# An expert router whose prefix over tiles, first tiles and two choices are computed another way

**Profile.** The page is one execution under the profiler, slowest core; times in us unless marked ns, Lnnn a source line. Parts: engine busy times, 40 slices in busy tenths (PEclk is TensorE's granted clock), DMA queues, the critical chain, the costliest instruction groups (busy, mean ns, idle before and its releaser), DMA issues. The chain is left out here.

```text
span 469.9 us, 8352 instructions
## 1 busy us (share of the span) xinstructions
PE 357.3 (76%) x2606; PEld 261.6 (56%) x2607; DVE 320.6 (68%) x708; ACT 208.4 (44%) x388; POOL 152.6 (32%) x163
## 2 busy tenths in 40 slices
PE   0998054879999758645668777999899989999920
PEld 0998042545555557324445546777677767777720
DVE  2746998757879774678887863766666656666615
ACT  1242142755544625634356343555555545555400
POOL 7280020225675550044546970111212221122110
PEclk9999667999999886758889997999999999999975
DMA  7960039033555640033142021111111111110026
GB/s 231 390 157 1 0 86 273 13 107 74 161 157 162 187 134 0 1 119 108 60 145 96 2 98 40 34 41 41 39 41 42 41 37 34 39 39 28 19 64 187
DMA packets 30139, 41.42 MB, mean 88 GB/s; under 512 B 4202, under 2 KB 22458, under 8 KB 30106
## 3 DMA queue, kind: packets, MB, share of 16 engines
q1 hardware_dynamic: 27898, 35.99, 26.0%
q0 software_dynamic: 2208, 4.99, 3.1%
HBM read 31.65 MB, written 9.32 MB: 87 GB/s over the span
## 5 line engine op out<-in xcount | busy, mean ns | idle before, releaser
L1137 PE MATMUL ps<-slots,front 128*128 (+5 forms) x1536 | 236.2, 306 | 16.4 <-DVE slots L844 6.4
L1137 PEld LDWEIGHTS ps<-slots,front 128*128 128x128 f16 (+1 forms) x1536 | 145.9, 104 | 71.0 <-issue 19.9
L1051 DVE TENSOR_TENSOR front<-front 128x384 f16<-128x384 f32 x72 | 43.6, 606 | 48.1 <-ACT front L686 48.1
L498 POOL TENSOR_TENSOR slots<-stage,slots 128x768 f16<-128x768 f32 (+1 forms) x27 | 51.5, 1907 | 42.4 <-ACT slots L573 40.6
L686 ACT ACTIVATE front<-front 128x384 f16<-128x384 f32 x72 | 37.6, 522 | 57.4 <-DVE front L1045 56.1
L680 ACT ACTIVATE front<-ps 128x384 f32<-128x384 f32 x72 | 35.0, 486 | 63.0 <-PE ps L1137 61.5
L497 POOL TENSOR_TENSOR slots<-stage,slots 64x768 f16<-64x768 f32 x18 | 29.7, 1651 | 94.4 <-ACT slots L571 94.0
L1343 PE MATMUL ps<-id,front 128*128 128x128 f16 x432 | 36.8, 222 | 25.2 <-DVE front L1051 20.8
L1037 DVE TENSOR_SCALAR front<-ps 128x384 f32<-128x384 f32 x72 | 39.8, 553 | 19.1 <-PE ps L1137 18.8
L537 POOL DMA_INDIRECT y_rows<-front,y_at x26 | 25.2, 968 | 74.3 <-DVE front L1066 74.3
L1343 PEld LDWEIGHTS ps<-id,front 128*128 128x128 f16 x432 | 28.2, 99 | 37.4 <-DVE front L1051 25.5
(11 more groups left out here) (198 smaller groups left out, 437.8 us busy)
## 6 DMA issues: line engine op xcount, KB each, us to landing
stage<-in_w SPq DMA_DIRECT2D x18, 384.0 KB, 3.4
stage<-in_w SPq DMA_DIRECT2D x36, 192.0 KB, 4.0
stage<-in_w SPq DMA_DIRECT2D x9, 576.0 KB
slots<-in_xtok SPq DMA_DIRECT2D x10, 384.0 KB, 6.9
x_rows<-slots SPq DMA_DIRECT2D x1, 3341.0 KB, 15.9
front<-x_rows SPq DMA_DIRECT2D x26, 128.5 KB, 2.1
slots<-y_rows SPq DMA_DIRECT2D x8, 192.0 KB, 4.2
out<-h_tok SPq DMA_DIRECT2D x8, 96.0 KB
```

Source lines behind the costliest of these rows:

```text
L498: pool.tensor_tensor(w[:, 1, :], stage[:, r, 0:n], w[:, 0, :], ALU.subtract).then_inc(lo_split, 1)
L1051: dve.tensor_tensor(hhl[:, hh, 1, :], hid[:, hh, :], hhl[:, hh, 0, :], ALU.subtract).then_inc(lo_done, 1)
L1137: return pe.matmul(o, lhsT, rhs, start=first, stop=last, skip_group_check=True)
```

**Old kernel.**

- time, median of 3 runs: 474.13 us (472.17 to 478.05)
- the profiled execution: 471.98 us, span 469.9 us
- mean granted TensorE clock: 0.905 of full speed
- TensorE products: 357.3 us busy (76%), 2606 instructions
- VectorE: 320.6 us busy (68%), 708 instructions
- ScalarE: 208.4 us busy (44%)
- GpSimd: 152.6 us busy (32%)
- the shared tiles and the router: about 189 to 281 us from the span's start
- the routed tiles: about 285 to 452 us

**Computes.**

```python
scores = jnp.sqrt(jax.nn.softplus(flat @ gate_w))
routed_scores = scores + gate_bias
_, indices = jax.lax.top_k(routed_scores, K)                 # K = 2
weights = jnp.take_along_axis(scores, indices, axis=1)
weights = weights / jnp.clip(weights.sum(axis=-1, keepdims=True), 1e-06)
combine = jnp.zeros((N, E)).at[jnp.arange(N)[:, None], indices].add(weights)   # E = 8
y = _expert(flat, w1s, w2s, w3s)                             # the shared expert
gate_h = jnp.minimum(jnp.einsum('td,edi->eti', flat, w1), LIMIT)
up_h = jnp.clip(jnp.einsum('td,edi->eti', flat, w3), -LIMIT, LIMIT)
out_e = jnp.einsum('eti,eid->etd', jax.nn.silu(gate_h) * up_h, w2)
return y + jnp.einsum('etd,te->td', out_e, combine)
```

**Modification.** The sum over the tiles moves to TensorE: the product of the choices by the upper triangle is followed, in the same accumulation, by nine products by ones, each over the choices of fewer tiles and shifted by one tile more, so that PSUM holds the count of all earlier tokens; ten products of 8 columns by ones add up the totals per expert. The running sum over experts takes three shifted adds over a zero-padded row instead of eight adds of one column. Both choices are handled in one operation of 160 elements where there was one of 80 for each. The pieces also move forward within the loop: first tiles behind half tile (1, 0), slots behind (1, 1), places behind (2, 1), weights behind (3, 1).

```diff
--- before.py
+++ after.py
@@ -168,10 +168,9 @@
         gr = sb("gr", [P, 4, TILES])
         tab = sb("tab", [P, NTAB])
         upper_sb = sb("upper_sb", [P, P])
-        run = sb("run", [P, TILES + 1, E])
-        tiles_of = sb("tiles_of", [P, E])
-        first_tile = sb("first_tile", [P, E + 1])
-        counts = sb("counts", [P, 2, TILES * E])
+        cum = sb("cum", [P, 4, 2 * E])
+        first_tile = cum[:, 3, E - 1:2 * E]
+        counts = sb("counts", [P, (TILES + 1) * E])
         scratch = sb("scratch", [P, ROUTED * E])
         wk = sb("wk", [P, TOPK, TILES])
         slot_f = sb("slot_f", [P, TOPK, TILES])
@@ -976,39 +975,37 @@
 
             def chosen():
 
-                real = tab[:, T_REAL:T_REAL + TILES].rearrange("p (t a) -> p t a", a=1).to_broadcast([P, TILES, E])
-                for k in range(TOPK):
-                    link(dve.tensor_tensor(v3(10 + k), v3(10 + k), real, ALU.mult))
+                real = tab[:, T_REAL:T_REAL + TILES].rearrange("p (k t a) -> p k t a", k=1, a=1).to_broadcast([P, TOPK, TILES, E])
+                both = G[:, 10:12, :].rearrange("p k (t e) -> p k t e", e=E)
+                link(dve.tensor_tensor(both, both, real, ALU.mult))
                 dve.tensor_tensor(G[:, 12, :], G[:, 10, :], G[:, 11, :], ALU.add).then_inc(chosen_ready, 1)
 
             def copy_counts():
                 dve.wait_ge(counts_ready, 1)
-                dve.tensor_copy(counts[:, :, :], ps[:, 7, 0:2 * TILES * E].rearrange("p (k n) -> p k n", k=2)).then_inc(counts_copied, 1)
+                dve.tensor_copy(counts[:, :], ps[:, 7, 0:(TILES + 1) * E]).then_inc(counts_copied, 1)
                 dve.wait_ge(counts_copied, 1)
 
-            def sum_counts():
-
-                link(dve.memset(run[:, 0, :], 0.0))
-                for t in range(TILES):
-                    link(dve.tensor_tensor(run[:, t + 1, :], run[:, t, :], counts[:, 1, t * E:(t + 1) * E], ALU.add))
-
             def first_tiles():
+
+                link(dve.memset(cum[:, :, :], 0.0))
                 sc = scratch[:, 0:E * TILES].rearrange("p (e k) -> p e k", e=E)
-                link(dve.tensor_tensor(sc, run[:, TILES, :].rearrange("p (e a) -> p e a", a=1).to_broadcast([P, E, TILES]),
+                link(dve.tensor_tensor(sc, counts[:, TILES * E:].rearrange("p (e a) -> p e a", a=1).to_broadcast([P, E, TILES]),
                                        tab[:, T_FULL:T_FULL + TILES].rearrange("p (a k) -> p a k", a=1).to_broadcast([P, E, TILES]), ALU.is_gt))
-                link(dve.tensor_reduce(tiles_of[:, :], sc, AX.X, ALU.add))
-                link(dve.memset(first_tile[:, 0:1], 0.0))
-                for e in range(E):
-                    link(dve.tensor_tensor(first_tile[:, e + 1:e + 2], first_tile[:, e:e + 1], tiles_of[:, e:e + 1], ALU.add))
+                link(dve.tensor_reduce(cum[:, 0, E:], sc, AX.X, ALU.add))
+                for i in range(3):
+                    link(dve.tensor_tensor(cum[:, i + 1, E:], cum[:, i, E:], cum[:, i, E - (1 << i):2 * E - (1 << i)], ALU.add))
+
+            def each_choice(dst, of):
+
+                two = G[:, 6:8, :]
+                link(dve.tensor_tensor(two, G[:, 10:12, :], G[:, of:of + 1, :].to_broadcast([P, TOPK, TILES * E]), ALU.mult))
+                link(dve.tensor_reduce(dst, two.rearrange("p k (t e) -> p k t e", e=E), AX.X, ALU.add))
 
             def token_slots():
 
-                link(dve.tensor_tensor(G[:, 8, :], counts[:, 0, :], run[:, 0:TILES, :].rearrange("p t e -> p (t e)"), ALU.add))
-                link(dve.tensor_scalar(gr[:, 0, 0:E], first_tile[:, 0:E], float(P), None, ALU.mult))
-                link(dve.tensor_tensor(v3(8), v3(8), gr[:, 0, 0:E].rearrange("p (a e) -> p a e", a=1).to_broadcast([P, TILES, E]), ALU.add))
-                for k in range(TOPK):
-                    link(dve.tensor_tensor(G[:, 9, :], G[:, 8, :], G[:, 10 + k, :], ALU.mult))
-                    link(dve.tensor_reduce(slot_f[:, k, :], v3(9), AX.X, ALU.add))
+                link(dve.scalar_tensor_tensor(out=v3(8), in0=first_tile[:, 0:E].rearrange("p (a e) -> p a e", a=1).to_broadcast([P, TILES, E]),
+                                              scalar=float(P), in1=counts[:, 0:TILES * E].rearrange("p (t e) -> p t e", e=E), op0=ALU.mult, op1=ALU.add))
+                each_choice(slot_f[:, :, :], 8)
                 dve.tensor_copy(slot_i[:, :, :], slot_f[:, :, :]).then_inc(slots_ready, 1)
 
             def tile_places():
@@ -1023,14 +1020,11 @@
 
             def token_weights():
 
-                for k in range(TOPK):
-                    link(dve.tensor_tensor(G[:, 8, :], G[:, 10 + k, :], G[:, 5, :], ALU.mult))
-                    link(dve.tensor_reduce(wk[:, k, :], v3(8), AX.X, ALU.add))
+                each_choice(wk[:, :, :], 5)
                 link(dve.tensor_tensor(gr[:, 2, :], wk[:, 0, :], wk[:, 1, :], ALU.add))
                 link(dve.tensor_scalar(gr[:, 2, :], gr[:, 2, :], 1e-6, None, ALU.max))
                 link(dve.reciprocal(gr[:, 3, :], gr[:, 2, :]))
-                for k in range(TOPK):
-                    link(dve.tensor_tensor(wk[:, k, :], wk[:, k, :], gr[:, 3, :], ALU.mult))
+                link(dve.tensor_tensor(wk[:, :, :], wk[:, :, :], gr[:, 3:4, :].to_broadcast([P, TOPK, TILES]), ALU.mult))
 
             def clip(s, hh):
                 dve.wait_ge(up_done, 2 * s + hh + 1)
@@ -1079,15 +1073,12 @@
                     chosen()
                 elif (s, hh) == (1, 0):
                     copy_counts()
+                    first_tiles()
                 elif (s, hh) == (1, 1):
-                    sum_counts()
-                elif (s, hh) == (2, 0):
-                    first_tiles()
+                    token_slots()
                 elif (s, hh) == (2, 1):
-                    token_slots()
+                    tile_places()
                 elif (s, hh) == (3, 1):
-                    tile_places()
-                elif (s, hh) == (4, 1):
                     token_weights()
 
             for s in range(TILES):
@@ -1314,8 +1305,12 @@
 
                 pe.wait_ge(chosen_ready, 1)
                 n8 = TILES * E
-                mm(ps[:, 7, 0:n8], upper_sb[:, :], gs[:, 12, :], True, True)
-                mm(ps[:, 7, n8:2 * n8], ones[:, :], gs[:, 12, :], True, True).then_inc(counts_ready, 1)
+                mm(ps[:, 7, 0:n8], upper_sb[:, :], gs[:, 12, :], True, False)
+                for d in range(1, TILES):
+                    mm(ps[:, 7, d * E:n8], ones[:, :], gs[:, 12, 0:n8 - d * E], False, d == TILES - 1)
+                for t in range(TILES):
+                    last = mm(ps[:, 7, n8:n8 + E], ones[:, :], gs[:, 12, t * E:(t + 1) * E], t == 0, t == TILES - 1)
+                last.then_inc(counts_ready, 1)
 
             def turn_x(s, rows):
                 at_least(pe, x_copied, s)
```

**Predicted.** VectorE was taken to bound the kernel where the change acts, delaying ScalarE's split before the scatters; 7.0 us saved and 4.3 lost gave 2.7 us earlier, 471.5 us, range 467.5 to 476.

**Effect.** New time over old: 1.0072, so slower.

The changed kernel takes 477.73 us (median of 12 runs, 472.64 to 482.21) against 473.38 us (median of 12 runs, 470.64 to 478.29) of the kernel before. The ratio is 1.0072, 95% interval 1.004 to 1.0103: slower by 0.7%, 1.9 to 4.9 us. Every ratio here is of fast runs alone, without those over 1.5% above the fastest of their kernel, and so it need not be the ratio of the two medians. The profiled execution took 476.74 us, its span is 474.9 us.

The account below looks back on a forecast made before the run.

Parts of the forecast that it names:

- The class with the chance of 0.95: Whole kernel: time within 2% of the kernel before, chance 0.95; faster by over 2% had 0.02, slower 0.03.
- the length of the products: TensorE's counting: 40 fp32 instructions instead of 4, 8.5 us at the low clock, about 6.2 if it rises; old four 0.93.
- the wide products behind: Shared tile's products after the counting: they run at the full clock and give back about 1.3 us.
- strongest way to the other side: TensorE's clock low over all 40 instructions, moved operations waiting for GpSimd as before: scatters 2 to 3 us later, 477 us.
- The savings on VectorE: VectorE's router work in the tile loop: together 7.0 us saved; savings in tiles 3 and 4 fall in slack.
- one operation less ahead of the counts: VectorE before the counts: one operation fewer saves 0.3 us.
- The slots where the sum over tiles had stood: VectorE: four slot operations of about 5 us replace the 7.0 us sum over tiles, saving 2 us.
- The places: VectorE: places, perhaps 4.5 us beside GpSimd, replace the token slots of 7.0 us, saving 2.5 us.
- Moving the first tiles away: VectorE: the first tiles' operations at 223.06 leave that place, 2.2 us.
- The chain: ScalarE's weight split, GpSimd's split, scatters, then routed tiles: only what happens before ScalarE's split at 239.24 counts.

**Why the prediction was wrong.**

The prediction was 471.5 us, 2.7 us faster, with a range of 467.5 to 476. The changed kernel took 477.73 us and is 3.4 us slower by the ratio (1.9 to 4.9). In the traces, counted from the start of the router (VectorE's first clip of the shared tiles; a clip is its first operation in each half tile), the routed tiles begin 2.5 us later. The class with the chance of 0.95, within 2%, was right; the direction and the range were not.

**The cause.** Twenty fp32 products hold TensorE for 8.56 us where two held it for 0.93, at a point where VectorE has nothing else to do and waits 6.5 us for the counts. All of it reaches the end. With only the sum over tiles put back on VectorE the kernel took 468.7 us, 1.1% less than before; with only 18 such products added to the kernel before it took 480.5 us, 1.5% more; with the same 20 products in f16 the changed kernel took 467.6 us, 1.8% less than before by the ratio, and its products 0.70 us. The rest of the change is therefore a gain, and the products turned it into a loss. The step to TensorE is not what was wrong, but its type: in f16 it starts the routed tiles 2.4 us earlier than the sum on VectorE does.

**The step that failed: the length of the products.** The prediction had the price per instruction right (0.21 us at the low clock, read from the gate's products; measured 8.56 us over 40) and then cut the total to 6.2 us, as the clock had risen about 3.3 us after the counting began in the kernel before. (Halving what is left after 3.3 us gives 5.9; the slip is small.) It also took 1.3 us back for the wide products behind, which would run at the full clock. The clock gave neither: it was granted at 0.50 over all 40 instructions and for most of the ten wide f16 products behind them, and rose only while those ran, as it had before. So the products cost 7.6 us more than the two of before (8.56 less 0.93), the ten wide ones behind them took 3.1 us where they had taken 2.8, and with 0.2 us saved ahead of the counts VectorE's next clip came 7.7 us later and not 4.3. The rise in the trace before had stood beside the wide products, not beside the narrow fp32 ones, and the gate's 30 narrow fp32 instructions, the nearest of their kind, had begun at six in 0.64 us and fallen to six in 1.28: in that trace the granted clock was 1.00 from 181.5 to 182.7 us and 0.50 from 183.4 on, while they ran. The prediction named a clock that stays low over all 40 instructions in its strongest way to the other side, and gave 477 us for it, yet ended its range at 476. That 477 lies so near the measured 477.73 is partly luck: it also wanted the moved operations to wait for GpSimd as often as before, which they did not, and the scatters 2 to 3 us later, where they came 1.6 us later.

**The savings on VectorE were right and somewhat too small.** Half tile (s, hh) is half hh of shared tile s. Between the clips of (1, 1) and (3, 0) 6.7 us were forecast, and the traces show 8.1 (7.7 us late at the first, 0.4 us early at the second); one operation less ahead of the counts was to give 0.3 and gave 0.2. The slots where the sum over tiles had stood were to save 2.0 us and saved 5.0: they took 2.0 us and not 5, as three of their four operations were done before GpSimd's split or did not wait for it. The places (the expert of each sorted tile) where the slots had stood were to save 2.5 and saved 3.4. Moving the first tiles away brought nothing, where 2.2 us were counted: with them gone, that half tile's own operations met the splits and took 1.55 and 2.05 us where they had taken 0.56 each. With the pieces moved alone and every operation as before the kernel took 472.8 us, a ratio of 0.998 (0.994 to 1.003), so the move by itself gave nothing that can be measured; at the same places the fewer and wider operations started the routed tiles 3.2 us earlier. These operations at the old places were not tested.

**What was left out: the splits move along.** The splits are the computing of the weights' high halves by ScalarE and of their low halves by GpSimd. GpSimd's follow ScalarE's, and those follow the tiles; a router that ends earlier leaves them beside the shared tile's own operations. In half tile (3, 0) two operations that took 0.56 us each took 1.55 and 1.32, and from the clip of that half tile to the first scatter it is 10.5 us instead of 8.6. All four kernels with the moved pieces show it, the changed one included (10.4 to 10.5 us). A further 0.9 us goes between the first scatter and the routed tiles (41.9 us for 40.9); the kernels with moved pieces have 41.7 to 42.1, the one with only products added 40.9. Three of the first ten scatters took 1.26 to 1.31 us there; what holds them was not tested. The sum comes out: 7.7 us later, 8.1 saved, then 1.9 and 0.9 lost, 2.5 us later (rounded).

The Trainium skill, in SBUF — State Buffer, section Who interferes with whom, says that a two-input operation of VectorE on SBUF competes with GpSimd's reads, and that a reduction never does. The traces here agree: the 128x80 product of two SBUF tiles takes 0.24 us alone and 1.4 to 2.45 beside a split, while every reduction beside one stays at 0.24 to 0.36. In these traces small one-input operations wait as well: the cast of the slots took 1.15 us beside a split and 0.18 clear of one, a scalar operation of the places 1.20 against 0.17.

The Trainium skill, in TensorE: Matmul & The Clock Gate, section Weight-path perf modes — Fast Weight Load (FWL) and DoubleRow, has a faster weight load for all types but fp32, in full loads of 128 columns. The traces agree: at the same granted clock of 0.50 a weight load for the counting took 0.04 us in f16 (19 in 0.73) and 0.22 in fp32 (38 in 8.23), and an fp32 product takes two instructions, so that one f16 product took 0.035 us (0.70 over 20) and one fp32 product 0.43 (8.56 over 20). All but one of the 20 products load the same matrix of ones; whether fewer loads would do was not tested.

**The chain was read rightly.** ScalarE's split, GpSimd's split, the scatters and the routed tiles follow each other in every trace, and 8 us put in at the counts came out as 8.2 us at the routed tiles. The stretch ahead of the router that ran at the low clock in the changed kernel's trace (0.50 from 104 to 112 us) isn't the cause: the kernel with the sum back on VectorE has it too and is 1.1% faster than before. Whether such stretches come at another rate in one of these programs stays open.

**What to carry to other kernels.**

Narrow fp32 products were paid by the instruction and not by the columns (0.21 us for 8 and 16 columns in the gate, 0.23 for 80 in the kernel before, at the same clock): small exact numbers such as counts and masks go through TensorE in f16, 20 products in 0.70 us, and not in fp32, 8.56 us. Work moved off the engine that bounds a loop costs its full length again if that engine then waits for the result. For a forecast, keep the pace read at the low clock until a row shows the clock rising beside work of the same kind. Compare two traces from an event that both have just ahead of the change, and not from the start of the span: here that was a difference of 3.0 us.

**What the runs showed of the hardware that was not expected.**

TensorE, busy without a gap for 8.5 us with fp32 products of 8 to 80 columns, was granted 0.50 of its clock throughout; it rose to 1.00 after 3.1 us of wide f16 products behind them. In the kernel before with the products added it rose only 4.8 us into the f16 products behind (0.50 up to 219.0 us, they begin at 214.26), in the kernel before, with four fp32 instructions ahead of them, 2.4 us into them. An f16 product of 8 to 80 columns took 0.035 us at that clock, a twelfth of the fp32 one's 0.43.
